# Attention in a macaron block: the copies out of PSUM move from ScalarE to VectorE

## The chip, the cores and the metric

The kernel runs on one core of one Trainium2 chip. The metric is the time of one execution on the device in microseconds. TensorE (PE) does the matmuls, VectorE (DVE) maxima and other work on whole tiles, ScalarE (ACT) exponentials and copies, GpSimd (POOL) small work, SyncE (SP) issues the transfers.

## What is computed

Two layers of a network over 2048 tokens of width 256. Each layer has a half-weighted feed-forward part, an attention with 16 heads of width 16, and the half-weighted feed-forward part again. Cut to the attention of the first layer:

```python
qkv = jnp.einsum('bsd,de->bse', x, W_qkv)
q, k, v = jnp.split(qkv, 3, axis=-1)            # then 16 heads of 16
attn = jnp.einsum('bhqd,bhkd->bhqk', q, k) / math.sqrt(HEAD_DIM)
attn = attn + alibi_bias(...) + causal_mask(...)
attn = jax.nn.softmax(attn, axis=-1)
y = jnp.einsum('bhqk,bhkd->bhqd', attn, v)      # then W_o
```

The second layer's attention is the same with rotary positions in place of the bias. The change touches the attention of both layers and nothing else.

## The kernel before

`attention_phase` (L921) runs once per layer. A **step** is one block of 512 queries and one group of four heads; there are 16 steps (`STEPS`, query block outermost), numbered 0 to 15. A step has 4, 8, 12 or 16 **units** of 128 keys, since a later block of queries sees more keys; `first[st]` is the first unit of step st. Each unit takes two **places** p, one for each pair of heads. So a step of the last query block has 32 places.

The five engines run queues written out by hand, and each waits on semaphores alone. At a place p:

- TensorE does `scores` (L1076: two score tiles, keys by queries, into one of three banks), then `max_products` (L1041: the same products the other way round, queries by keys, for the maxima of the step that comes next), then at some places `maxima_rows` or `output`, and last `values` of the place three earlier (L1096: probabilities times values, added up in bank `OB`).
- VectorE does `maxima` (L1159: the largest entry of two product banks), at the end of a step's maxima `finish_maxima`, and at `out_place` `normalise` (L1185: reciprocal of the sums and a multiplication).
- ScalarE does `exps` (L1249: two exponentials of score tiles), at `row_place` the copy `rows` (L1241), and when the last values matmul of a step is issued, at place 2 * first[st + 1] + 2, the copy `copy_out` (L1261).

Maxima run about a step ahead: `due(p)` says how many maxima are to be done before place p, which is one per place within a query block, and up to two per place where the block of queries changes. The maxima of step st end 8 places before the step begins. GpSimd then splits them into three bf16 parts (L1224 to L1234), two places later TensorE transposes these into rows (`maxima_rows`, L1115), the copy `rows` brings them from PSUM to SBUF (`ctt`, 12 partitions by 512), and SP's `rows` (L1297) sends them into the query tiles, six places ahead of the step's first score.

Products, row transposes and output transposes share a ring of two PSUM slots (`slot_bank`): TensorE waits in `open_slot` until the reader of the slot's former content is done. The counter `ring` of each reader follows TensorE's order. The finished output of a step lies in bank 7 (`OB`). `copy_out` waits for the step's last values matmul (`s.pv`) and for the output transposes of the step before (`s.ot`), and brings 128 by 512 fp32 to SBUF (`osb`). TensorE's first `values` of the next step, one place on, waits for that copy (`s.ose`, L1104), since it writes the same bank; one place later `output` transposes `osb`.

The lines of the steps that follow, on ScalarE:

```python
e.activation(ctt[:, :], psb[0:MROWS * HG, 0:BLK], ACT.Copy).then_inc(s.ctc, 1)      # L1247 rows
e.activation(pr[:, un % PB, h, off:BLK], g.ps[:, i % SB, off:BLK], ACT.Exp, ...)    # L1258 exps
e.activation(osb[:, :], g.ps[:, OB, :], ACT.Copy).then_inc(s.ose, 1)                # L1265 copy_out
```

Of the kernel before, what the change touches and what calls it, by code (L numbers as in the profile page):

```python
# [23 lines left out]
BF16 = mybir.dt.bfloat16  # L24
ALU = mybir.AluOpType
ACT = mybir.ActivationFunctionType
# [6 lines left out]
BLK = 512  # L33
# [9 lines left out]
HG = 4  # L43
# [8 lines left out]
MROWS = 3  # L52
# [9 lines left out]
def named(g, nc, prefix, names):  # L62

    sems = [nc.alloc_semaphore(name=f"{prefix}_{n}") for n in names.split()]
    g.sems += sems
    return namedtuple("Semaphores", names)(*sems)
# [854 lines left out]
def attention_phase(nc, g, name, rope, a, qx, splits, small):  # L921
# [7 lines left out]
    with ExitStack() as ctx:  # L929
        s = named(g, nc, name, names)  # L930

        def sb(n, shape, dt, c=ctx):
            return c.enter_context(nc.sbuf_tensor(f"{name}_{n}", shape, dt))
# [7 lines left out]
        ctt = sb("ct", [MROWS * HG, BLK], F32R)  # L941
# [4 lines left out]
        osb = sb("o", [P, BLK], F32)  # L946
        rinv = sb("rinv", [P, TPB, HG], F32)
        pr = sb("probs", [P, PB, HG, BLK], F32)
        SB, OB = 3, 7
# [3 lines left out]
        NS = len(STEPS)  # L953
        first = [0]
        mbase = [0]
# [3 lines left out]
        UNITS = first[-1]  # L959
        LAG, LEAD = 3, 4  # L960
        PLACES = 2 * UNITS + LAG
        AHEAD = (0, 0, 1, 1, 1, 1, 2, 2)
        EARLY = mbase[1] + 2


        def where(unit):

            st = max(i for i in range(NS) if first[i] <= unit)
            return st, unit - first[st]

        def maxima_place(st):

            return max(0, 2 * (first[st] - LEAD))

        def row_place(st):
            return maxima_place(st) + 2

        def out_place(st):

            return 2 * first[st + 1] + LAG + 1  # L980

        def due(p):

            for st in range(NS):
                end = maxima_place(st)
                if p < end:
                    begin = maxima_place(st - 1)
                    return mbase[st] + -(-(mbase[st + 1] - mbase[st]) * (p - begin) // (end - begin))
            return mbase[NS]

        def max_item(k):

            st = max(i for i in range(NS) if mbase[i] <= k)
            qb = STEPS[st][0]
            p, rest = divmod(k - mbase[st], TPB * (qb + 1))
            t, c = divmod(rest, qb + 1)
            return st, qb, p, t, c, BLK if c < qb else (t + 1) * P
# [5 lines left out]
        def key_tile(st, u):  # L1003
            qb = STEPS[st][0]
            return (TPB * qb + u, u * P) if u < TPB else (u - TPB, 0)
# [5 lines left out]
        def slot_bank(r):  # L1011
            return SB + 2 * (r % 2)

        def ahead(i):

            return range(sum(AHEAD[:i]), sum(AHEAD[:i + 1]))
# [137 lines left out]
        @block.vector  # L1154
        def _(e):
            ring = 0
            read = 0

            def maxima(k, bank=None):  # L1159
                nonlocal ring, read  # L1160
                st, qb, p, t, c, w = max_item(k)
                if bank is None:
                    bank = slot_bank(ring)
                    ring += 1
                e.wait_ge(s.amm, 2 * k + 2)
                e.tensor_reduce(mp[:, st % 2, 2 * p:2 * p + 2, t, c], g.ps[:, bank:bank + 2, 0:w], AX.X, ALU.max).then_inc(s.mx, 1)  # L1166
                read += 1
                if k + 1 == mbase[st + 1]:
                    finish_maxima(st)

            def finish_maxima(st):
                qb = STEPS[st][0]
                e.wait_ge(s.mx, read)
                if st:
                    e.wait_ge(s.cfin, st)
                e.tensor_reduce(cneg[:, :, :].rearrange("p h t -> p (h t)"),  # L1176
                                mp[:, st % 2, :, :, 0:qb + 1].rearrange("p h t c -> p (h t) c"), AX.X, ALU.max,
                                negate=True).then_inc(s.cm, 1)

            def first_maxima(i):  # L1180

                for k in ahead(i):
                    maxima(k, 0)

            def normalise(st):  # L1185
                nonlocal ring, read
                if st == 0:
                    kv.parts_stored(e)
                e.wait_ge(s.ot, st + 1)
                if st == NS - 1:  # L1190
                    e.wait_ge(s.mx, read)
                po = g.ps[:, slot_bank(ring), :].rearrange("p (t h w) -> p t h w", t=TPB, h=HG)
                e.reciprocal(rinv[:, :, :], po[:, :, :, HD]).then_inc(s.ri, 1)  # L1193
                e.wait_ge(s.ri, st + 1)
                yv = g.y[:, st * TPB:(st + 1) * TPB, :].rearrange("p t (h d) -> p t h d", h=HG)
                e.tensor_tensor(yv, po[:, :, :, 0:HD], rinv[:, :, :].unsqueeze(3).broadcast_to([P, TPB, HG, HD]),
                                ALU.mult).then_inc(s.mx, 1)
                ring += 1
                read += 1

            kv.vector(e, first_maxima)
            for k in range(mbase[1], EARLY):
                maxima(k)
            ring += 1
            for k in range(EARLY, due(0)):
                maxima(k)
            for p in range(PLACES):
                for k in range(due(p), due(p + 1)):
                    maxima(k)
                for st in range(1, NS):  # L1210
                    if p == row_place(st):
                        ring += 1
                for st in range(NS - 1):
                    if p == out_place(st):
                        normalise(st)
            normalise(NS - 1)
            e.wait_ge(s.mx, read)

# [17 lines left out]
        @block.scalar  # L1236
        def _(e):
            kv.scalar(e)
            ring = EARLY - mbase[1]

            def rows(st, bank):  # L1241

                e.wait_ge(s.ct, st + 1)
                if st:
                    e.wait_ge(s.cdma, 32 * st)
                psb = g.ps[:, bank, :].bitcast(BF16)
                e.activation(ctt[:, :], psb[0:MROWS * HG, 0:BLK], ACT.Copy).then_inc(s.ctc, 1)  # L1247

            def exps(un, half):  # L1249
                st, u = where(un)  # L1250
                off = key_tile(st, u)[1]
                for x in range(2):
                    h = 2 * half + x
                    i = 4 * un + h
                    e.wait_ge(s.st, i + 1)
                    if h == 0 and un >= PB:
                        e.wait_ge(s.pv, un - PB + 1)
                    e.activation(pr[:, un % PB, h, off:BLK], g.ps[:, i % SB, off:BLK], ACT.Exp,  # L1258
                                 scale=HD ** -0.5).then_inc(s.ex, 1)

            def copy_out(st):  # L1261
                e.wait_ge(s.pv, first[st + 1])
                if st:
                    e.wait_ge(s.ot, st)
                e.activation(osb[:, :], g.ps[:, OB, :], ACT.Copy).then_inc(s.ose, 1)  # L1265

            rows(0, slot_bank(ring))
            ring = due(0) - mbase[1] + 1
            for p in range(PLACES):
                if p < 2 * UNITS:  # L1270
                    exps(p // 2, p % 2)
                ring += due(p + 1) - due(p)
                for st in range(1, NS):
                    if p == row_place(st):
                        rows(st, slot_bank(ring))
                        ring += 1
                for st in range(NS - 1):
                    if p == out_place(st):
                        ring += 1
                    if p == 2 * first[st + 1] + LAG - 1:  # L1280
                        copy_out(st)
            copy_out(NS - 1)

        @block.sync
        def _(e):
# [295 lines left out]
```

## Time and profile before

| | |
|---|---|
| median of the runs shown (three) | 1806.38 us (1805.32 to 1822.72) |
| the profiled execution | 1802.62 us, of which the span is 1800.4 us |
| attention of the first layer, first exponential to last copy | 259.6 to 694.1 us of the span |
| attention of the second layer | 1134.2 to 1588.0 us of the span |

The span is the time from the first to the last instruction of one profiled execution. Busy time is the time in which an engine has an instruction at work. Names such as l_att_probs stand for both layers' tiles. A step's stretch is taken from its first exponential to the next step's; for step 13 of the first layer that is 577.91 to 618.50 us.

### The profile page before, as it was taken

To read this page: it belongs to the slowest core of one execution; us is meant where nothing else is said; L and a number is where in the kernel's file an instruction comes from. 1 tells how busy PE (TensorE), PEld (TensorE's weight loads), DVE (VectorE), ACT (ScalarE), POOL (GpSimd) and SP (SyncE) were. 2 spreads that over 40 slices of the span, in tenths; PEclk is the share of its full clock that TensorE was granted. 3 is DMA by queue.
4 is the path that set the end of the run, shared out by engine and by line. 5 is a ranking of instruction groups with operands and counts; after the bars stand their busy time and mean duration, and the time that the engine had idled before them with its cause. 6 is when DMAs were issued, how large, how long until landed. Compare 5 with 4: busy or idle time off the path is not lost. (4 is left out here: it accounts for less than half of the span.)

```text
span 1800.4 us, 33059 instructions
## 1 busy us (share of the span) xinstructions
PE 1556.4 (86%) x13324; PEld 972.3 (54%) x13324; DVE 1283.4 (71%) x1864; ACT 950.9 (53%) x1889; POOL 306.7 (17%) x326
## 2 busy tenths in 40 slices
PE   1598878989999999887799689899999999997996
PEld 0487744444434436676588567444444444366885
DVE  8655647888898832564599786687888988025996
ACT  3345324767777784454334222456686788733342
POOL 5333100000000000232043432000000000030433
PEclk9999869999999999898899888698999999788998
DMA  5000769100000000100100058640000000020000
GB/s 201 24 1 0 127 184 129 34 14 24 13 20 7 2 2 3 46 1 24 35 1 1 1 116 199 87 69 14 20 17 16 11 2 2 2 71 1 12 12 24
DMA packets 37857, 70.54 MB, mean 39 GB/s; under 512 B 5411, under 2 KB 13219, under 8 KB 36645
## 3 DMA queue, kind: packets, MB, share of 16 engines
q1 hardware_dynamic: 37716, 68.58, 16.8%
q8 instruction: 99, 1.62, 0.4%
q14 instruction: 42, 0.34, 0.1%
HBM read 48.90 MB, written 22.15 MB: 39 GB/s over the span
## 5 line engine op out<-in xcount | busy, mean ns | idle before, releaser
L1166 DVE TENSOR_REDUCE l_att_maxima<-psum 128x2 f32<-128x1024 f32 (+3 forms) x640 | 665.0, 1063 | 135.3 <-PE psum L1064 127.6
L1258 ACT ACTIVATE l_att_probs<-psum 128x512 f32<-128x512 f32 (+3 forms) x1280 | 605.6, 531 | 250.3 <-PE psum L1092 227.8
L1109 PE MATMUL psum<-l_att_probs,l_att_v 128*17 128x256 f32 (+2 forms) x4608 | 363.5, 389 | 1.2 <-ACT l_att_o L1265 0.9
L1092 PE MATMUL psum<-l_att_qt,l_kt 51*128 51x512 f32 (+6 forms) x1280 | 331.6, 470 | 7.5 <-ACT l_att_probs L1258 7.5
L1064 PE MATMUL psum<-l_kt,l_att_qt 59*128 59x512 f32 (+7 forms) x1280 | 285.2, 422 | 5.0 <-DVE l_att_maxima L1166 2.6
L1092 PEld LDWEIGHTS psum<-l_att_qt,l_kt 59*128 59x128 f32 (+1 forms) x1280 | 142.6, 194 | 174.0 <-ACT l_att_probs L1258 161.8
L1109 PEld LDWEIGHTS psum<-l_att_probs,l_att_v 128*17 128x17 f32 x4608 | 79.5, 96 | 150.5 <-issue 101.7
L1064 PEld LDWEIGHTS psum<-l_kt,l_att_qt 59*128 59x128 f32 (+1 forms) x1280 | 139.1, 199 | 19.5 <-DVE l_att_maxima L1166 17.4
L1228 POOL CAST l_att_crow<-l_att_cneg 128x16 bf16<-128x16 f32 x32 | 8.1, 252 | 812.6 <-DVE l_att_cneg L1176 812.6
L1061 PE MATMUL psum<-tri 64*128 64x128 bf16 x1024 | 89.1, 237 | 22.0 <-DVE l_att_maxima L1166 18.8
L1090 PEld LDWEIGHTS psum<-tri 64*128 64x128 bf16 x1024 | 33.7, 96 | 101.8 <-ACT l_att_probs L1258 65.6
L1090 PE MATMUL psum<-tri 64*128 64x128 bf16 x1024 | 82.4, 228 | 1.9 <-DMA l_att_qt<-l_att_ct 1.7
L1193 DVE RECIPROCAL l_att_rinv<-psum 128x16 f32<-128x16 f32 x32 | 8.0, 250 | 106.3 <-PE psum L1128 106.3
L1061 PEld LDWEIGHTS psum<-tri 64*128 64x128 bf16 x1024 | 35.8, 101 | 59.8 <-DVE l_att_maxima L1166 34.3
L580 POOL TENSOR_TENSOR ffn1b_hl<-ffn1b_abs,ffn1b_hh 128x512 fp32r<-128x512 f32 x32 | 51.7, 1643 | 84.6 <-ACT ffn1b_hh L438 84.6
L580 POOL TENSOR_TENSOR ffn1a_hl<-ffn1a_abs,ffn1a_hh 128x512 fp32r<-128x512 f32 x32 | 51.7, 1644 | 84.6 <-ACT ffn1a_hh L438 84.6
L136 POOL TENSOR_TENSOR rstd<-var,mhalf 128x4 f32<-128x4 f32 x24 | 24.7, 1027 | 224.8 <-DVE var L115 224.8
L361 PE MATMUL psum<-ffn0b_xh,w_ternary 128*128 128x512 f32 x128 | 53.1, 415 | 9.2 <-DVE ffn0b_h L485 7.8
L361 PE MATMUL psum<-ffn0a_xh,w_ternary 128*128 128x512 f32 x128 | 52.9, 413 | 9.1 <-DVE ffn0a_h L485 7.7
L361 PE MATMUL psum<-ffn1b_xh,wgu_h 128*128 128x512 f32 x128 | 51.5, 402 | 3.9 <-DVE ffn1b_xl L158 2.8
L361 PE MATMUL psum<-ffn1a_xh,wgu_h 128*128 128x512 f32 x128 | 51.3, 400 | 3.9 <-DVE ffn1a_xl L158 2.8
L372 PE MATMUL psum<-wdn_h,ffn1b_hh 128*128 128x256 f32 x128 | 38.8, 303 | 15.6 <-DVE x_resident L532 8.9
(205 smaller groups left out, 2914.5 us busy)
## 6 DMA issues: line engine op xcount, KB each, us to landing
l_kt<-qk_scratch SPq DMA_DIRECT2D x48, 256.0 KB, 10.6
qk_scratch<-l_att_kv_parts SPq DMA_DIRECT2D x22, 512.0 KB, 7.3
l_att_qt<-qk_scratch SPq DMA_DIRECT2D x168, 64.0 KB
qk_scratch<-y SPq DMA_DIRECT2D x10, 512.0 KB, 10.7
set_raw<-in_w_gu SPq DMA_DIRECT2D x2, 1024.0 KB, 6.4
x_resident<-in_x SPq DMA_DIRECT2D x1, 2048.0 KB, 15.4
y<-in_w_gu SPq DMA_DIRECT2D x1, 2048.0 KB, 8.1
raw_down<-in_w_dn SPq DMA_DIRECT2D x2, 1024.0 KB, 8.0
```

The lines of the kernel that those rows point to most:

```text
L136: e.tensor_tensor(g.rstd[:, :], g.var[:, :], g.mhalf[:, :], ALU.pow).then_inc(s.rstd, 1)
L361: ins = e.matmul(g.ps[:, slots[c] + half, :], w_up[w][:, k, col:col + P], xp[x][:, k, :], start=k == 0 and q == 0, stop=k == KD - 1 and q ...
L372: ins = e.matmul(g.ps[:, 6 + j // 2, (j % 2) * D:(j % 2 + 1) * D], hp[x][:, u, i, j * P:(j + 1) * P], w_dn[w][:, u * GCH + i, :], start=u ...
L580: e.tensor_tensor(hl[:, c // GCH, c % GCH, :], hs[:, c // GCH, c % GCH, :], hh[:, c // GCH, c % GCH, :].bitcast(F32), ALU.subtract).then_i ...
L1061: e.matmul(g.ps[:, bank + x, w - P:w], g.tri[half, (2 + m) * P:(3 + m) * P], g.tri[half, m * P:(m + 1) * P], start=m == 0, stop=False, ski ...
L1064: e.matmul(g.ps[:, bank + x, 0:w], qt[rows_of(x), pair, t * P:(t + 1) * P], g.kt[rows_of(x), pair, c * BLK:c * BLK + w], start=c < qb, sto ...
L1090: e.matmul(g.ps[:, i % SB, off:off + P], g.tri[rows, c * P:(c + 1) * P], g.tri[rows, (2 + c) * P:(3 + c) * P], start=c == 0, stop=False, s ...
L1092: e.matmul(g.ps[:, i % SB, off:BLK], g.kt[rows_of(x), hp, kt * P:(kt + 1) * P], qt[rows_of(x), hp, off:BLK], start=u >= TPB, stop=True, sk ...
L1109: ins = e.matmul(g.ps[h * VW:h * VW + HD + 1, OB, lo:hi], g.v[:, kt, STEPS[st][1] * HG + h, :], pr[:, un % PB, h, lo:hi], start=u == 0 and ...
L1166: e.tensor_reduce(mp[:, st % 2, 2 * p:2 * p + 2, t, c], g.ps[:, bank:bank + 2, 0:w], AX.X, ALU.max).then_inc(s.mx, 1)
L1228: e.tensor_copy(cr[:, 0], whole).then_inc(s.cp, 1)
L1258: e.activation(pr[:, un % PB, h, off:BLK], g.ps[:, i % SB, off:BLK], ACT.Exp, scale=HD ** -0.5).then_inc(s.ex, 1)
```

## The change

The copy `rows` and the copy `copy_out` are issued by VectorE, as `tensor_copy`, with the same waits and the same semaphores. On VectorE `rows` stands behind the maxima of its place, and `copy_out` behind the maxima, the rows and the `normalise` of its place. ScalarE is left with the exponentials, in a plain loop.

```diff
+            def rows(st):
+                nonlocal ring
+                e.wait_ge(s.ct, st + 1)
+                if st:
+                    e.wait_ge(s.cdma, 32 * st)
+                psb = g.ps[:, slot_bank(ring), :].bitcast(BF16)
+                e.tensor_copy(ctt[:, :], psb[0:MROWS * HG, 0:BLK]).then_inc(s.ctc, 1)
+                ring += 1
+
+            def copy_out(st):
+                e.wait_ge(s.pv, first[st + 1])
+                if st:
+                    e.wait_ge(s.ot, st)
+                e.tensor_copy(osb[:, :], g.ps[:, OB, :]).then_inc(s.ose, 1)
+
@@ VectorE's queue
             for k in range(mbase[1], EARLY):
                 maxima(k)
-            ring += 1
+            rows(0)
             for k in range(EARLY, due(0)):
                 maxima(k)
             for p in range(PLACES):
@@
                     maxima(k)
                 for st in range(1, NS):
                     if p == row_place(st):
-                        ring += 1
+                        rows(st)
                 for st in range(NS - 1):
                     if p == out_place(st):
                         normalise(st)
+                    if p == 2 * first[st + 1] + LAG - 1:
+                        copy_out(st)
+            copy_out(NS - 1)
             normalise(NS - 1)
@@ ScalarE's queue: rows and copy_out are taken out, and
-            for p in range(PLACES):
-                if p < 2 * UNITS:
-                    exps(p // 2, p % 2)
...
+            for p in range(2 * UNITS):
+                exps(p // 2, p % 2)
```

## Rows read from the trace of the kernel before

**Rows 1.** The page, part 1: engine, busy us, share of span, instructions.

```profile
PE 1556.4 (86%) x13324; PEld 972.3 (54%) x13324; DVE 1283.4 (71%) x1864; ACT 950.9 (53%) x1889; POOL 306.7 (17%) x326
```

**Rows 2.** Windows: stretch, its length, busy us by engine, granted clock, DMA share, GB/s.

```profile
577.91:618.50 40.59, 39.85 (x442) 16.55 (x440) 36.07 (x35) 32.87 (x67) 1.02 (x4) 1.00 0.01 2
657.60:693.52 35.92, 35.04 (x359) 13.92 (x358) 0.68 (x2) 31.21 (x67) 0.00 (x0) 1.00 0.01 1
1537.77:1587.45 49.68, 48.79 (x359) 15.03 (x358) 0.68 (x2) 32.19 (x67) 0.00 (x0) 0.62 0.00 1
398.90:402.30 3.40, 3.40 (x20) 1.15 (x16) 1.23 (x1) 1.94 (x4) 0.00 (x0) 0.50 0.03 7
```

**Rows 3.** Groups by line and shape: busy us, mean ns, idle before, and its releasers.

```profile
L1166 DVE TENSOR_REDUCE l_att_maxima<-psum 128x2 f32<-128x1024 f32 x448 | 538.2, 1224 | 92.9 <-PE psum L1064 90.0
L1258 ACT ACTIVATE l_att_probs<-psum 128x512 f32<-128x512 f32 x896 | 479.6, 596 | 135.2 <-PE psum L1092 113.2
L1265 ACT ACTIVATE l_att_o<-psum 128x512 f32<-128x512 f32 x32 | 19.0, 593 | 3.9 <-PE psum L1109 3.9
L1247 ACT ACTIVATE l_att_ct<-psum 12x512 fp32r<-12x512 bf16 x32 | 18.5, 577 | 19.0 <-PE psum L1119 19.0
```

**Rows 4.** Timeline, end of step 12: start, length, engine, line, idle before it.

```profile
580.72 1.23 DVE L1166 TENSOR_REDUCE l_att_maxima<-psum 128x2 f32<-128x1024 f32 x1
581.28 0.60 ACT L1265 ACTIVATE l_att_o<-psum 128x512 f32<-128x512 f32 x1
582.02 0.63 PE L1109 MATMUL psum<-l_att_probs,l_att_v 128*17 128x256 f32 x8
583.35 1.23 DVE L1166 TENSOR_REDUCE l_att_maxima<-psum 128x2 f32<-128x1024 f32 x1 [0.30 <-PE psum L1064]
```

**Rows 5.** Line L1265, who waited for it (us, times); page's group of score matmuls.

```profile
  PE psum L1109: 0.9, 3
...
L1092 PE MATMUL psum<-l_att_qt,l_kt 51*128 51x512 f32 (+6 forms) x1280 | 331.6, 470 | 7.5 <-ACT l_att_probs L1258 7.5
```

**Rows 6.** Timeline, first layer: last copy of rows, last copy of outputs.

```profile
651.75 0.57 ACT L1247 ACTIVATE l_att_ct<-psum 12x512 fp32r<-12x512 bf16 x1
652.23 1.05 ACT L1258 ACTIVATE l_att_probs<-psum 128x512 f32<-128x512 f32 x2
...
693.52 0.60 ACT L1265 ACTIVATE l_att_o<-psum 128x512 f32<-128x512 f32 x1 [1.18 <-PE psum L1109]
694.17 0.65 PE L1128 MATMUL psum<-consts,l_att_o 128*128 128x128 f32 x4 [0.72 <-ACT l_att_o L1265]
```

**Rows 7.** Groups by shape: other work of VectorE on 512 columns.

```profile
L235 DVE TENSOR_SCALAR set_scale<-psum 128x512 bf16<-128x512 f32 x12 | 8.2, 684 | 4.3 <-PE psum L223 4.3
...
L825 DVE CAST brow<-y 1x512 fp32r<-1x512 f32 x1 | 0.4, 417 | 0.0
...
L775 DVE SCALAR_TENSOR_TENSOR y<-psum,bqk,y 128x512 f32<-128x512 f32 x16 | 12.0, 749 | 15.1 <-PE psum L711 14.5
```

**Rows 8.** Timeline, VectorE behind the place of a copy of rows, step 12.

```profile
571.93 0.43 DVE L1166 TENSOR_REDUCE l_att_maxima<-psum 128x2 f32<-128x256 f32 x1 [0.56 <-PE psum L1064]
573.15 1.23 DVE L1166 TENSOR_REDUCE l_att_maxima<-psum 128x2 f32<-128x1024 f32 x1 [0.79 <-PE psum L1064]
```

**Rows 9.** Timeline, end of step 6, two maxima in the place.

```profile
386.26 1.22 DVE L1166 TENSOR_REDUCE l_att_maxima<-psum 128x2 f32<-128x1024 f32 x1
386.79 0.63 PE L1109 MATMUL psum<-l_att_probs,l_att_v 128*17 128x256 f32 x8
387.39 0.68 DVE L1166 TENSOR_REDUCE l_att_maxima<-psum 128x2 f32<-128x512 f32 x1
```

**Rows 10.** Timeline, behind the end of step 7: the output's transposes.

```profile
412.98 0.30 PE L1128 MATMUL psum<-consts,l_att_o 128*128 128x128 f32 x1 [0.23 <-DVE l_att_maxima L1166]
```

**Rows 11.** Timeline, end of step 2, where the rows' copy falls in too.

```profile
307.19 1.23 DVE L1166 TENSOR_REDUCE l_att_maxima<-psum 128x2 f32<-128x1024 f32 x1 [0.34 <-PE psum L1064]
308.88 0.63 PE L1109 MATMUL psum<-l_att_probs,l_att_v 128*17 128x256 f32 x8
```

More of the change, by code:

```diff
@@ L1238, in _ @@
             kv.scalar(e)
[L1239 to L1247, printed above, removed]
             def exps(un, half):
@@ L1259, in exps @@
                                  scale=HD ** -0.5).then_inc(s.ex, 1)
[L1261 to L1268, printed above, removed]
-            for p in range(PLACES):
-                if p < 2 * UNITS:
-                    exps(p // 2, p % 2)
[L1272 to L1282, printed above, removed]
+            for p in range(2 * UNITS):
+                exps(p // 2, p % 2)
         @block.sync
```

## Prediction

> **What bounds the kernel now.** The page comes first: TensorE is busy for 1556 of 1800 us, VectorE for 1283, ScalarE for 951 [rows 1]. By that ScalarE is far from being the bound, but the shares are means over stages, so the next view is the windows by step of the attention [rows 2]. A step of the last query block (32 places) takes 40.59 us; in it TensorE is busy 39.85, VectorE 36.07 and ScalarE 32.87, and every engine has about one item per place of 40.59 / 32 = 1.27 us. The groups by shape say why: a full maximum takes VectorE 1224 ns, two exponentials take ScalarE 2 x 596 ns [rows 3]. A full place costs VectorE and ScalarE nearly the 1.27 us that it costs TensorE, so order decides as much as load. Only the last step of each layer, in which no maxima are left, runs at ScalarE's pace (35.92 / 32 = 1.12 us per place, about two exponentials).
>
> Then the timeline where one step ends and the next begins. The reader is to see in [rows 4] that the copy of the finished outputs on ScalarE (581.28 to 581.88) waits for the step's last values matmul alone and is over when TensorE gets to the first values matmul of the next step (582.02, with no idle time noted before it). So the copy is just hidden. And VectorE is then in the middle of a maximum that runs from 580.72 to 581.95. The waits on the copy say the same: over all 32 copies, TensorE's values matmuls waited 0.9 us, three times [rows 5]. The copies are on no critical path as long as they start on time.
>
> **The change, part by part.** *Taken off ScalarE*: 32 copies of outputs at 593 ns and 32 of rows at 577 ns, 37.5 us of busy time [rows 3]. Nearly all of it is worth nothing: in a step of the last block ScalarE has 40.59 - 32.87 = 7.7 us without work [rows 2], and its exponentials set the pace only at the end of a layer. There one copy of rows stands between back-to-back exponentials (651.75, next at 652.23 [rows 6]), which gives back 0.48 us, less what TensorE's transposes take there; I take 0.4 per layer.
>
> *Put on VectorE*: the same 64 copies. The trace shows no copy of 512 fp32 columns out of PSUM on VectorE. The nearest row is an operation with one source, 128x512 fp32 out of PSUM: 684 ns; a CAST of as many columns that both reads and writes SBUF took 417 ns [rows 7]. I take 0.68, since the source is what it shares with the copy, and keep 0.42 as the lower bound and 0.75 as the upper (VectorE's dearest operation over 128x512 out of PSUM, with three sources, took 749 ns [rows 7]). The Trainium skill, "VectorE: DVE Perf Modes", section "Why PSUM operands drop a tier", says that an fp32 operand in PSUM holds an operation at one element per cycle; by that rule the 417 ns of the CAST are out of reach and the sum is the 16.0 us below, by the CAST's row alone it would be 6.4. No run here shows the copy itself yet.
>
> *Copies of rows, new place*: on VectorE behind the maximum of that place. In [rows 8] the maximum behind it starts at 571.93 after 0.56 us of idle time, so the one of the place ended at 571.37; that next one is short (0.43 us), and behind it VectorE idles for 0.79 us. A copy of 0.68 starts about 0.09 before the end of the instruction ahead of it (as maxima in a row do: 386.26 + 1.22 against 387.39 [rows 9]), so it ends at 571.96 and makes the short one 0.04 late, which the 0.79 us behind it swallow. The queue for the rows' transfers (SP) gets them later by less than a place, six places ahead of the scores that need them. I cost these at nothing; without that idle time each would cost up to 0.59. At the start of a layer nothing covers the first one: 0.1 more than ScalarE's 577 ns.
>
> *Copies of outputs, new place*: the expensive part. VectorE runs its queue in order, and the copy stands behind the maximum of its place. In [rows 4] it can start at 581.95 - 0.09 = 581.86, ends at 582.54, and TensorE hears of it 0.05 us later (as 693.52 + 0.60 against 694.17 [rows 6]): 582.59 instead of 582.02, **0.57 us late**. The values matmul holds TensorE's queue, and behind it stand the next scores, the next products and the transposes of the output. ScalarE waits for those scores and VectorE for those products (it idled 0.30 already before the maximum of 583.35 [rows 4]), so nobody works ahead, and the whole pipeline moves by the 0.57. Where VectorE is then back to back for some places, its chain starts from that late maximum too. So I take the shift as lost.
>
> By step of a layer, 16 copies of outputs:
> - Steps 3, 4, 5, 10 to 13, as in [rows 4]: 7 x 0.57 = 4.0.
> - Step 6, where two maxima fall in the place: the second ends at 387.48, the copy can end at 388.07, the values start at 388.12 instead of 386.79 [rows 9]: 1.33.
> - Steps 7 to 9: the same 0.57, but there TensorE's output transposes waited 0.23 us for a maximum, which now ends earlier beside TensorE's own work, so that some 0.2 is won back [rows 10]: 3 x 0.37 = 1.1.
> - Steps 0 to 2, where the rows' copy falls in the same place ahead of it: 308.42 + 2 x 0.59 + 0.05 = 309.65 against 308.88 [rows 11], 0.77. Three of these would be 2.3; two lie in a stretch where TensorE waits for other things as well, so the bounds are 0 and 2.3 and I take 1.7.
> - Steps 14 and 15, without a maximum ahead: only the longer copy, 2 x 0.09 = 0.2.
>
> Per layer 4.0 + 1.3 + 1.1 + 1.7 + 0.2 + 0.1 (first rows) - 0.4 (ScalarE's own pace) = 8.0; two layers **16.0 us**. With the copy at 0.42 the terms are 7 x 0.31, 1.07, 3 x 0.11, 0, 0, 0, -0.4, that is 3.2 per layer, 6.4 in all; with 0.75 and all 2.3 about 9.5 per layer, 19.
>
> The profiled execution took 1802.62 us (span 1800.4 and 2.2 around it): 1802.6 + 16.0 = 1818.6. The median of the runs shown is 1806.4, 3.8 above it, and the forecast is for a median: **1822.5 us**, 0.9% slower.
>
> **The rivals.** *A, the pipeline catches up* (no change): if TensorE makes up the 0.57 in the places behind a step's end, where queries meet only part of the keys and its work is short, only the ends of the layers are left: 0.2 + 0.1 - 0.4 and step 6, about 1.2 per layer, 1802.6 + 2.4 + 3.8 = 1809. For it: VectorE idles 0.30 there; against it: the idle time is a wait for TensorE itself.
>
> *B, ScalarE was the pace* (faster): TensorE's score matmuls name ScalarE's exponentials as what ended their idle time [rows 5]. If each copy delayed the exponentials and these the scores, 64 times 0.48 us come back, 31 us: 1806.4 - 31 = 1776. It decides only where ScalarE has no idle time behind a copy. Against it: that idle time is 7.5 us over all 1280 of them [rows 5], and ScalarE has 7.7 us without work in a step [rows 2].
>
> *C, TensorE's clock falls* (slower than forecast). The last step of the second layer shows the price: granted clock 0.62 on average and 49.68 us, against 35.92 at 1.00 in the first layer [rows 2], that is 13.8 us for (1 - 0.62) / 0.5 = 76% of the step, 37.8 us, at the lower level, 1.2 GHz: 0.37 us per us. Short falls stand elsewhere, as one of 3.4 us at the granted clock 0.50 in step 7 of the first layer [rows 2], 1.2 us by that price. New stalls of 0.6 to 1.3 us are such gaps in TensorE's work. If half of the 16 late ends from step 6 on, two layers counted, meet one such fall, 10 us come on top: 1832; with one last step more at the lower level 1846. The same last step without a fall would take 13.8 off. The Trainium skill, "TensorE: Matmul & The Clock Gate", section "HAM oscillation — how this bites in real kernels", tells of gaps in TensorE's work that throw it to the lower clock again and again; the two rows of the last step agree that one piece of code can run at either level.
>
> **How the numbers follow.** Forecast as summed (range of its own 1812 to 1826): 0.62. A: 0.14. B: 0.06. C: 0.18. About 1% is what a measurement of this kernel can tell from no change, here 1824.4. Of the forecast's own range two fifths lie above that, and nearly all of C: slower 0.62 x 0.42 + 0.18 = 0.44; B gives faster 0.06; the rest is 0.50. The range of 8 in 10 goes from A's 1809 to 1838, inside C, and leaves out B and the worst of C.
>
> **What would show it.** Right: copies of some 0.68 us on VectorE; at a regular end of a step the copy of outputs starts at the end of a maximum, and the first values matmul names it as what it waited for, with about 0.5 us of idle time on TensorE, some 24 times; a step of the last block takes 41.2 instead of 40.6 us; the last step stays at 35.9 where the clock is at 1.00; the maxima behind a copy of rows start within 0.1 us of their old distance. Wrong: a copy of 0.42; steps as long as before although TensorE waits (A); steps shorter than before, and ScalarE without idle time (B); more stretches at the lower clock (C).

## The result, and the profile after

The changed kernel takes 1835.86 us (median of four runs, 1832.39 to 1838.36) against 1805.85 for the kernel before (four runs beside them): a ratio of 1.0193, with an interval of 1.0155 to 1.023. It is slower by 30 us. Ratios, here and below, leave out runs over 1.5% above the fastest of their kernel (of these eight, the 1822.72 of the kernel before); by the medians of all runs it is 1.7%. The direction and the range were right, the size was not: 0.9% was forecast, 1.7 to 1.9% came.

The page of the changed kernel, part 1 and two groups of part 5 (columns as in [rows 1] and [rows 3]):

```profile
span 1832.7 us, 33059 instructions
...
PE 1574.7 (86%) x13324; PEld 984.4 (54%) x13324; DVE 1322.0 (72%) x1928; ACT 921.3 (50%) x1825; POOL 307.0 (17%) x326
...
L1109 PE MATMUL psum<-l_att_probs,l_att_v 128*17 128x256 f32 (+2 forms) x4608 | 368.2, 393 | 21.0 <-ACT l_att_probs L1266 10.5
...
L1198 DVE COPY l_att_o<-psum 128x512 f32<-128x512 f32 x32 | 21.8, 680 | 89.1 <-PE psum L1109 89.1
```

The values matmuls in the page of the kernel before:

```profile
L1109 PE MATMUL psum<-l_att_probs,l_att_v 128*17 128x256 f32 (+2 forms) x4608 | 363.5, 389 | 1.2 <-ACT l_att_o L1265 0.9
```

ScalarE is rid of 30 us of busy time against [rows 1], VectorE has 39 us more, and TensorE, with exactly as many instructions, is busy for 18 us longer. TensorE's idle time before its values matmuls has grown from 1.2 to 21.0 us. The copy takes VectorE 680 ns, the value that the forecast took. The line of the copy, with those who waited for it (us, times); its number in [rows 5] was 0.9 us in 3 waits:

```profile
who waited for it (us, times):
  PE psum L1109: 10.4, 12
  PEld psum L1128: 2.6, 2
  PE psum L1128: 1.6, 2
```

The timeline at the end of step 12, first layer, the place of [rows 4]:

```profile
595.37 2.48 DVE L1166 TENSOR_REDUCE l_att_maxima<-psum 128x2 f32<-128x1024 f32 x2
...
597.76 0.68 DVE L1198 COPY l_att_o<-psum 128x512 f32<-128x512 f32 x1
598.35 0.95 DVE L1166 TENSOR_REDUCE l_att_maxima<-psum 128x2 f32<-128x768 f32 x1
...
598.58 0.62 PE L1109 MATMUL psum<-l_att_probs,l_att_v 128*17 128x256 f32 x8 [0.66 <-ACT l_att_probs L1266]
```

The copy starts 0.09 before the end of the maximum ahead of it (597.85), ends at 598.44, and the first values matmul of the next step starts 0.14 behind that, after 0.66 us of idle time. The profile puts that wait down to ScalarE, but the copy ended last: the exponentials that this matmul reads, those of the place three earlier, had been over for more than 2 us. That is also why the list of waiters above shows only 12 of the late copies: by the idle times, the first values matmul of a step waits 0.45 to 1.35 us at 28 of the 30 places where one step follows another. The whole step is longer by the same 0.66. Windows of the changed kernel (columns as in [rows 2], whose first two rows are those of the same stretches before): step 13 and step 15 of the first layer, then the attention of either layer from its first exponential to its last copy:

```profile
593.80:635.05 41.25, 39.84 (x442) 16.55 (x440) 37.13 (x37) 31.97 (x65) 1.02 (x4) 1.00 0.01 3
674.59:710.62 36.03, 35.05 (x359) 13.89 (x358) 1.37 (x3) 30.82 (x65) 0.00 (x0) 1.00 0.01 2
...
261.65:710.62 448.97, 421.35 (x4626) 188.01 (x4622) 348.94 (x380) 302.33 (x640) 15.18 (x60) 0.96 0.15 26
1153.38:1620.62 467.24, 438.59 (x4626) 191.25 (x4622) 348.87 (x381) 303.48 (x640) 15.19 (x60) 0.90 0.15 23
```

And the attention of both layers in the kernel before:

```profile
259.62:693.52 433.90, 414.19 (x4626) 184.37 (x4622) 330.87 (x350) 316.00 (x671) 15.06 (x60) 0.98 0.16 27
1134.15:1587.44 453.29, 433.93 (x4626) 188.63 (x4622) 331.28 (x350) 317.11 (x670) 15.11 (x60) 0.91 0.15 24
```

The two layers are longer by 15.1 and 13.9 us, and the granted clock is lower in both (0.96 for 0.98, 0.90 for 0.91). In these stretches of the two profiled executions, 34 us more stand at the lower of the clock's two levels, 1.2 GHz. So the loss has two parts: copies that come late, and a clock that falls more often. The experiments take them apart.

How the clock moves this kernel must be known first. The unchanged kernel, run 55 times beside the experiments, took 1785.6 to 1827.1 us, with a median near 1807 on each of three chips. Each run's mean granted clock gives its time at the lower level: (1 - clock) / 0.5 of the span. A straight line through the 55 pairs is time = 1705 us + 0.387 us for each us at the lower level (correlation 0.98). Below, "direct" is what a kernel's mean time is above that line, and the clock's part is 0.387 times its additional time at the lower level. Kernel before: 263 to 275 us of it by chip, on average 267.

### The profile page after: what moved, and what is told of

It reads as the page before. It is cut to its first block and busy times, and to the rows that moved or that the text cites. A ratio compares the mean times of both kernels' runs of the same rounds, so it can differ in the third digit from the quotient of the medians.

```text
span 1832.7 us, 33059 instructions
## 1 busy us (share of the span) xinstructions
PE 1574.7 (86%) x13324; PEld 984.4 (54%) x13324; DVE 1322.0 (72%) x1928; ACT 921.3 (50%) x1825; POOL 307.0 (17%) x326
## 5 line engine op out<-in xcount | busy, mean ns | idle before, releaser
L1266 ACT ACTIVATE l_att_probs<-psum 128x512 f32<-128x512 f32 (+3 forms) x1280 | 605.8, 532 | 328.8 <-PE psum L1092 305.8
L1109 PE MATMUL psum<-l_att_probs,l_att_v 128*17 128x256 f32 (+2 forms) x4608 | 368.2, 393 | 21.0 <-ACT l_att_probs L1266 10.5
L1064 PE MATMUL psum<-l_kt,l_att_qt 59*128 59x512 f32 (+7 forms) x1280 | 289.4, 430 | 4.3 <-DVE l_att_maxima L1166 2.0
L1198 DVE COPY l_att_o<-psum 128x512 f32<-128x512 f32 x32 | 21.8, 680 | 89.1 <-PE psum L1109 89.1
```

What stands on the lines that cost most here:

```text
L1064: e.matmul(g.ps[:, bank + x, 0:w], qt[rows_of(x), pair, t * P:(t + 1) * P], g.kt[rows_of(x), pair, c * BLK:c * BLK + w], start=c < qb, sto ...
L1109: ins = e.matmul(g.ps[h * VW:h * VW + HD + 1, OB, lo:hi], g.v[:, kt, STEPS[st][1] * HG + h, :], pr[:, un % PB, h, lo:hi], start=u == 0 and ...
L1198: e.tensor_copy(osb[:, :], g.ps[:, OB, :]).then_inc(s.ose, 1)
```

## The experiments

| kernel | median us | ratio, interval | us at the lower level | direct, us |
|---|---|---|---|---|
| e7: the change again | 1837.24 | 1.0160 (1.0101 to 1.0219) | 307 | 14 |
| e1: outputs only | 1829.95 | 1.0151 (1.0042 to 1.0261) | 287 | 15 |
| e2: rows only | 1808.80 | 0.9997 (0.9946 to 1.0047) | 272 | 0 |
| e3: late copy on ScalarE | 1823.77 | 1.0091 (1.0040 to 1.0142) | 277 | 10 |
| e4: short copy on VectorE | 1819.74 | 1.0118 (1.0000 to 1.0236) | 284 | 5 |
| e5: change, waits filled | 1835.45 | 1.0109 (1.0021 to 1.0196) | 273 | 19 |
| e10: change, copy ahead of maxima | 1834.73 | 1.0150 (1.0090 to 1.0209) | 302 | 12 |
| e8: before, last step filled | 1804.73 | 0.9958 (0.9911 to 1.0004) | 237 | 7 |
| e11: the same, thinner | 1797.00 | 0.9980 (0.9949 to 1.0011) | 231 | 4 |
| e12: e8 and more filling | 1806.61 | 1.0001 (0.9971 to 1.0032) | 252 | 8 |

From step 7 on, a step that runs wholly at the full clock repeats within 0.03 us from one execution of the change to the next, so one profile of each kernel is enough there. Totals of four runs (e1, e4, e5, e7, e10) leave the direct column uncertain by several us; the others have 10 or 12.

### Which of the two copies it is

e1 moves `copy_out` alone (its whole part of the diff, `rows` stays on ScalarE), e2 moves `rows` alone.

> Only the copy of outputs moves to VectorE; the rows stay on ScalarE. Late copy (the copy waits behind a maximum, the next values matmul waits for it, and TensorE's clock falls more often for it): nearly the whole loss, 1826 to 1838 us, a regular end of a step (step 12, 40.59 us before) 0.65 us longer. Rows' slots (the ring's slot is read later): about 1815. Load (VectorE's 40 us of added work as such): half the loss, about 1820.

> Only the rows move to VectorE; the copy of outputs stays on ScalarE. Late copy: no loss, 1800 to 1808 us, step 12 at 40.6 us. Rows' slots: 10 us or more above before, longer steps 6, 7, 10 and 11. Load: half the loss, about 1820.

Step 12 of the first layer, window of e1:

```profile
547.94:589.18 41.24, 39.83 (x442) 16.55 (x440) 36.56 (x36) 32.43 (x65) 1.02 (x4) 1.00 0.05 12
```

and of e2:

```profile
539.97:580.57 40.60, 39.86 (x442) 16.54 (x440) 36.64 (x36) 32.43 (x66) 1.02 (x4) 1.00 0.04 13
```

The outputs' copy alone brings all of the 0.66 us (41.24 as in the change), the rows' copy nothing, although it puts slightly more on VectorE (36.64 against 36.56). From step 7 on every step of e2 without a fall of the clock lies within 0.03 us of before, but for step 14, which is 0.25 shorter in both layers: that is what ScalarE gets back. In total e2 can't be told from the kernel before, and e1 has the whole direct loss of the change (15 and 14 us).

### Is it VectorE, or the lateness?

e3 leaves the copies on ScalarE and puts a second copy of the outputs, into a tile that nobody reads, ahead of the real one. Nothing is put on VectorE; the copy is late by one copy.

```diff
+                e.activation(junk[:, :], g.ps[:, OB, :], ACT.Copy)
                 e.activation(osb[:, :], g.ps[:, OB, :], ACT.Copy).then_inc(s.ose, 1)
```

> The kernel before, with a copy of the same 128x512 out of PSUM into a spare tile ahead of each copy of outputs, both on ScalarE. VectorE is untouched. Late copy: the copy ends 0.49 us later, 582.37 in place of 581.88 in step 12, the next values 0.40 us later; a regular step is 0.4 us longer, and with the transitions and some clock falls 1812 to 1824 us. Rows' slots and load: no change but ScalarE's own, 1806 us.

Timeline of e3, end of step 11:

```profile
549.19 0.60 ACT L1266 ACTIVATE l_att_junk<-psum 128x512 f32<-128x512 f32 x1
...
549.68 0.59 ACT L1267 ACTIVATE l_att_o<-psum 128x512 f32<-128x512 f32 x1
...
550.42 0.63 PE L1110 MATMUL psum<-l_att_probs,l_att_v 128*17 128x256 f32 x8 [0.48 <-ACT l_att_o L1267]
```

Its window of step 12:

```profile
545.81:586.90 41.09, 39.87 (x442) 16.55 (x440) 36.07 (x35) 33.38 (x67) 1.02 (x4) 1.00 0.04 12
```

The real copy starts 0.49 later, TensorE waits 0.48, and the step grows by 0.50 (41.09 against 40.59). VectorE is as busy as in [rows 2] (36.07). A late copy costs its lateness whichever engine makes it; what VectorE adds is that its queue makes the copy late, and 0.09 us of length.

e4 is the change with the copy cut to 128 of 512 columns; the other columns of the outputs are left out.

```diff
-                e.tensor_copy(osb[:, :], g.ps[:, OB, :]).then_inc(s.ose, 1)
+                n = BLK if st == 0 else P
+                e.tensor_copy(osb[:, 0:n], g.ps[:, OB, 0:n]).then_inc(s.ose, 1)
```

> The changed kernel with the copy of outputs on VectorE cut from 512 to 128 columns (from the second step of a layer on the other columns of the outputs are left out). The copy should take 0.28 in place of 0.68 us. Late copy: the values are 0.17 in place of 0.57 us late, so a regular step is 0.26 us longer than before (0.66 less 0.40), 1810 to 1822 us in all. Load: VectorE loses 13 of its 39 us, about 1825.

The line of that copy (minimum, median and maximum ns):

```profile
L1199 DVE COPY l_att_o<-psum x32: 268/281/669, 279.6 to 1600.5; 128x128 f32<-128x128 f32 x30, 128x512 f32<-128x512 f32 x2
```

The window of step 12 in e4:

```profile
546.24:587.11 40.87, 39.87 (x442) 16.55 (x440) 36.78 (x37) 31.96 (x64) 1.00 (x4) 1.00 0.04 12
```

The copy is shorter by 0.40 us (0.281 for 0.680), and the step by 0.38 (40.87 for 41.25). What is left, 0.28 over the kernel before, is the later start (0.58: 581.86 for 581.28 in [rows 4]) less the 0.31 by which this copy is shorter than ScalarE's 593 ns. Behind the copies of steps 7 to 9 it is 0.03 to 0.08 instead of 0.45. So a regular late copy costs its place in the queue plus its length, without any cover. This shuts out rival A.

### The copy ahead of the maxima

e10 is the change with `copy_out` issued ahead of the maxima of its place.

```diff
+                for st in range(NS - 1):
+                    if p == 2 * first[st + 1] + LAG - 1:
+                        copy_out(st)
                 for k in range(due(p), due(p + 1)):
                     maxima(k)
```

> The changed kernel with the copy of outputs on VectorE ahead of the maximum of its place in place of behind it. Late copy: the copy ends in time for the values (581.96 against 582.02 in step 12), but the maximum of the place starts 1.1 us later, and TensorE's output transposes and products wait for it one place on: a regular end still costs 0.5 to 1 us, 1825 to 1840 us. If the order on VectorE were of no matter: as the changed kernel. If the late copy alone costs: back to 1806 to 1812 us.

Timeline of e10, end of step 12:

```profile
595.34 0.69 DVE L1198 COPY l_att_o<-psum 128x512 f32<-128x512 f32 x1 [0.59 <-PE psum L1109]
...
595.95 3.21 DVE L1166 TENSOR_REDUCE l_att_maxima<-psum 128x2 f32<-128x1024 f32 x3
...
596.18 0.63 PE L1109 MATMUL psum<-l_att_probs,l_att_v 128*17 128x256 f32 x8
...
597.22 0.19 PEld L1064 LDWEIGHTS psum<-l_kt,l_att_qt 59*128 59x128 f32 x2 [0.21 <-DVE l_att_maxima L1166]
...
598.18 0.63 PE L1128 MATMUL psum<-consts,l_att_o 128*128 128x128 f32 x4 [0.46 <-DVE l_att_maxima L1166]
```

The values matmul no longer waits (596.18, 0.15 behind the copy's end). But now VectorE stands idle for 0.59 until the outputs are finished, the maxima behind come late, and TensorE's products and output transposes wait for those (0.21 and 0.46). From this copy to the next it takes 41.39 us, where the change takes 41.25 and the kernel before 40.60. The stall was moved, not removed: VectorE has 36 us of maxima in a step of 40.6 us, and the time that it stands and waits for the outputs is missing for them.

### The clock's part

The change again, beside e5, e8 and e10:

> The changed kernel itself once more, on this chip, as the measure for the others: 1830 to 1840 us, granted clock about 0.918, a regular step 0.65 us longer than before.

It agrees: 1837.24 us, 307 us at the lower level (the four runs of the changed kernel above: 300), against 267 before (275 in the runs beside e7). That is 32 to 40 us more, by 0.387 some 12 to 15 us of the 30; the 14 us direct are the other half.

Where does the clock fall? The change lets the copy of step 6 (two maxima ahead of it) come latest. Timeline of the changed kernel there, some 84 places into the first layer:

```profile
397.32 0.68 DVE L1198 COPY l_att_o<-psum 128x512 f32<-128x512 f32 x1
...
398.14 0.63 PE L1109 MATMUL psum<-l_att_probs,l_att_v 128*17 128x256 f32 x8 [1.35 <-DVE l_att_o L1198]
...
400.83 1.04 PE L1128 MATMUL psum<-consts,l_att_o 128*128 128x128 f32 x4 [1.20 <-DVE l_att_maxima L1166]
401.81 1.06 PE L1109 MATMUL psum<-l_att_probs,l_att_v 128*17 128x256 f32 x8
```

TensorE waits 1.35 us for the copy and 1.20 us for the next maxima, and the eight values matmuls that took 0.63 then take 1.06. Not all of that is new: in the kernel before, the values do not wait here, but the same transposes wait 0.85 us. Timeline of the kernel before:

```profile
389.48 0.63 PE L1128 MATMUL psum<-consts,l_att_o 128*128 128x128 f32 x4 [0.85 <-DVE l_att_maxima L1166]
```

Window of the changed kernel, from those transposes on:

```profile
400.89:404.31 3.42, 3.42 (x28) 1.80 (x32) 1.68 (x4) 0.66 (x2) 0.00 (x0) 0.50 0.02 5
```

The same place in e7, second layer, where the fall (from 1294.2) lasts 27.3 us. Its window of step 7 has 34.84 us; before, at the full clock, it is 23.94:

```profile
1285.59:1320.43 34.84, 31.80 (x254) 13.57 (x252) 23.62 (x26) 14.72 (x32) 1.01 (x4) 0.62 0.06 17
```

Over all profiled executions, the clock fell within a place or two of this one in 8 of 8 layers of the change, e1, e7 and e10 (there behind the late maxima), for 3.4 to 27.3 us; in one layer of two in e3 and one of two in e4, where TensorE waits 0.28 and 0.96 us for the copy; in none of the 8 layers of before, e2, e8 and e11, where it is on time (nor in the two of e12, where idle matmuls fill the wait for the maxima as well). In the change, e1, e7 and e10 these falls last 20 us per execution on average, of the 20 to 40 us by which their time at the lower level lies above 267. (The fall of 3.4 us in [rows 2] stands in the same step, but seven places later.) e5 fills the waits: the changed kernel with pairs of idle matmuls, whose result nobody reads, in TensorE's queue ahead of the first values of a step and ahead of the row and output transposes where the block of queries changes.

```diff
+                            for x in range(2):
+                                e.matmul(g.ps[:, (2 * p + 2) % SB, 0:cols], g.kt[rows_of(0), hp, kt * P:(kt + 1) * P],
+                                         qt[rows_of(0), hp, 0:cols], start=True, stop=True, skip_group_check=True)
```

> The changed kernel with idle matmuls on TensorE (one to two pairs of 51x512, 0.4 to 0.9 us, into the score bank that is free) where it waits: ahead of the first values matmul of each step, and ahead of the transposes of rows and outputs where the block of queries changes. If the part of the loss that the late copies do not explain (about 13 us) comes from TensorE's clock falling in those waits: 1820 to 1826 us, mean granted clock up from 0.918 to 0.925 or more, steps 2 to 7 and 11 without low stretches. If the falls do not come from these waits: 1836 us or more, clock as before.

Timeline of e5 at that place (L1143 is the filler):

```profile
392.59 1.08 PE L1143 MATMUL psum<-l_att_qt,l_kt 59*128 59x512 f32 x4
...
394.11 0.62 PE L1109 MATMUL psum<-l_att_probs,l_att_v 128*17 128x256 f32 x8 [0.44 <-DVE l_att_o L1217]
...
396.80 0.63 PE L1128 MATMUL psum<-consts,l_att_o 128*128 128x128 f32 x4 [0.29 <-DVE l_att_maxima L1185]
```

The window of step 7 in e5:

```profile
387.49:413.19 25.70, 24.39 (x266) 11.75 (x264) 22.77 (x26) 14.70 (x32) 1.00 (x4) 1.00 0.07 20
```

The copy still stands behind two maxima, but TensorE's idle time is down to 0.44 and 0.29, and the clock holds, here and in the second layer: 25.70 us against 27.27 in the change. So at this place it is TensorE's waits that bring the fall, as far as the two layers of one execution can show it. In total e5 gains nothing that can be told, and its forecast of 1820 to 1826 us failed: the median is 1835.45, with the clock at 0.920 to 0.922 in three runs and at 0.938 in the fourth (1812.6 us). Its profile shows other falls in the second layer (37.5 us in steps 2 and 3, and 10.2, 6.8 and 6.8 us in steps 6, 12 and 14), and the filler costs time of its own (step 10 of the first layer takes 34.06 us, in the change 33.77; 19 us direct against 14). Why the clock falls at those other places is open.

### What the clock is worth in the kernel before

e8 and e11 leave the copies on ScalarE and fill the last step of each layer, in which TensorE has no products left, with one idle pair per place into a free slot, of 256 columns in e8 and 128 in e11. e12 is e8 with the filling of e5 where the block of queries changes.

```diff
+                if row_place(NS - 1) + 2 <= p < 2 * UNITS:
+                    last_fill(p)
```

> The kernel before with one idle pair of matmuls of 51x256 in each place of the last step of a layer (from place 284), where no products for maxima are left. If the low clock of the last step (37 us at 0.50 in the second layer) comes from TensorE's thinner work there: the last step takes 36 to 37 us in both layers at a clock of 1.00, 1790 to 1800 us in all. If not: 1807 us or more, the last step of a layer still falls.

> The kernel before with a thinner idle pair in the last step of a layer (51x128 in place of 51x256 in each place). If the thinner pair still holds the clock: the last step takes 36 to 37 us in both layers (38.1 with the wider pair), 1790 to 1803 us in all, faster than the kernel before. If it is too thin: one or both last steps fall to 49 us as before, about 1808 us.

> The kernel before with the wider idle pairs in the last step (51x256) and idle pairs (51x512) ahead of the transposes of rows and outputs where the block of queries changes, where TensorE waits for VectorE. If the falls of the kernel before in steps 6 and 7 come from these waits: none there, last steps at 38.1 us, 1785 to 1800 us. If they come from elsewhere: as with the last step's pairs alone, 1800 to 1806 us.

Windows of the last step in e11, both layers:

```profile
660.77:697.90 37.13, 36.38 (x423) 16.89 (x420) 0.68 (x2) 32.14 (x65) 0.00 (x0) 1.00 0.01 1
1538.63:1577.10 38.47, 37.69 (x423) 17.11 (x420) 0.68 (x2) 32.10 (x65) 0.00 (x0) 0.96 0.01 2
```

In the second layer the step takes 38.47 us at 0.96 instead of the 49.68 at 0.62 of [rows 2]; in the first, where the clock held anyway, the filler costs 1.2. With the wider pair (e8) both last steps take 38.0 us at 1.00; the forecast for either kernel was 36 to 37. The medians of e8 and e11 lie 4 and 8 us below the kernel before, and e11's 12 runs spread over 18 us where before's 23 spread over 37. But the intervals of both ratios reach past 1, so neither is shown to be faster, and the 1790 to 1800 us forecast for e8 were missed. By the table the filler itself costs 4 to 7 us. More filling (e12) is no better: 252 us at the lower level over its 12 runs, where e8 has 237. Its profiled execution, with 1824.41 us one of its four longest, has no fall in steps 6 and 7 of the first layer but 15.8 us in step 6 of the second, so its forecast of none there held in one layer only.

## Why the prediction was right or wrong

**What bounds the kernel: right.** Order, not load, decided. With ScalarE 30 us lighter and VectorE 39 us heavier, a regular step was set by the sum of neither: with the rows' copies on VectorE (e2), step 12 is as long as before.

**Price of the copy: right.** 0.68 was taken, 0.680 measured; the row of the TENSOR_SCALAR out of PSUM was the right neighbour, and the 417 ns of the CAST are out. The rule of the Trainium skill, "VectorE: DVE Perf Modes", section "Why PSUM operands drop a tier", by which an fp32 operand in PSUM holds an operation at one element per cycle, agrees with that. From 128 to 512 columns the copy grows by 0.40 us, 1.04 ns for each column.

**Copies of rows: right.** Nothing lost, in e2 and in the change. ScalarE's gain at the end of a layer was put at 0.4 and is 0.25 (e2, step 14).

**Copies of outputs: right in place and mechanism, too small in size: 8.2 us over the terms of this table instead of 6.3.** Per layer, in steps without a fall of the clock or with as much of it as before (the copy of step s lengthens step s + 1):

| copy of step | forecast, us | measured, us |
|---|---|---|
| 3, 4 | 0.57 each | 0.74, 0.73 |
| 11, 12 | 0.57 each | 0.66, 0.65 |
| 7, 8, 9 | 0.37 each | 0.45, 0.47, 0.45 |
| 10 | 0.57 | 1.00 |
| 6 | 1.33 | 1.64 |
| 2 | 0.77 | 0.87 |
| 13, with ScalarE's gain of 0.4 | 0.17 | 0.45 |
| 14 | 0.09 | 0.11 |

Some 0.09 of each is the handover to TensorE. The forecast took 0.05 from a transpose in [rows 6]; but [rows 4] held the right figure, a copy over at 581.88 and the values matmul at 582.02, 0.14 (the kernel before has 0.14 to 0.15 at 27 of its 30 such places). With it the working gives 582.68, 0.66 late, to the hundredth what was measured. For step 10 the pattern of [rows 4] was used without a look at its own place. There VectorE is in a row of maxima and behind TensorE. Timeline of the changed kernel, second layer:

```profile
1418.23 1.22 DVE L1166 TENSOR_REDUCE l_att_maxima<-psum 128x2 f32<-128x1024 f32 x1
...
1419.36 0.68 DVE L1198 COPY l_att_o<-psum 128x512 f32<-128x512 f32 x1
...
1420.19 0.63 PE L1109 MATMUL psum<-l_att_probs,l_att_v 128*17 128x256 f32 x8 [1.01 <-DVE l_att_o L1198]
```

The copy of step 5, forecast at 0.57, can be read from step 6 of the first layer, with one fall of 3.4 us in each: 26.00 us in e1 and e7, 25.41 and 25.42 in e8 and e11, 0.59. The copies of steps 0 and 1 were forecast at 0.9 together and cost next to nothing: steps 0 to 2 of the second layer, with 25.6 to 25.9 us at the lower level, took 47.9 to 48.1 us in before, e2, e8 and e11, and 48.2 and 48.0 in the change and e7. That is luck, since here the bounds 0 and 2.3 were all that the forecast had, and too much here made up for too little elsewhere. By the steps the sum is some 9 us per layer, 18 in all; the attention's 29.0 us less 0.387 times 34 us leave 15.9 in the two profiled executions; the straight line gives 15 and 14 for e1 and e7; 16.0 was forecast.

**Rivals A and B: wrong, as weighted.** Behind a regular end nothing is caught up (e3, e4); behind the copies of steps 7 to 9 TensorE waits 0.61 us and the step grows by 0.45, the part won back that the sum had. Without the copies ScalarE idles more, not less: its exponentials wait 328.8 us, before 250.3, and e2 gives back 0.25 a layer.

**Rival C: it happened, on top of the sum.** This is the step that failed. The clock was held to be another case with 0.18, and put at nothing in the sum. But the sum itself had new waits of 1.3 us in each layer, and [rows 2] showed a kernel whose clock falls already. With such waits certain, falls were to be expected here, and their mean belonged in the sum; the 10 us that rival C itself worked out would have made it 1832. Measured were 32 to 40 us more at the lower level, at 0.387 some 12 to 15 us, with which the forecast would have stood at 1835 to 1838. The price from the last step, 0.37, was good. That falls come at the worst waits is shown for one place of each layer (8 of 8 against none of 8 with the copy on time, none of 2 with the waits filled); of the rest of the additional time at the lower level only the amount is known, and its cause stays open.

**Chances: one was misread.** Two fifths of the forecast's own range, 1812 to 1826, were put above 1824.4; by an even spread it is 1.6 of 14 us, one ninth.

## What to carry to other kernels

A copy out of PSUM that frees a bank for TensorE belongs on the engine whose queue is empty when the data are ready: of the 0.66 us that a regular copy cost here, 0.09 is its greater length and the rest its place behind a 1.2 us maximum, and doing it ahead of the maximum only moved the stall. Work each late release out from its own place, with the handover that the same pair of engines shows there. Where a change puts waits of 1 us and more into a stream of matmuls whose clock already falls at times, as here, put the falls into the sum, not into a rival.

## What the runs showed of the hardware

One unchanged kernel took 1785.6 to 1827.1 us, 2.3% apart, and nearly all of that was TensorE's granted clock (0.942 in the fastest, 0.913 in the slowest). A profile of it is one draw: the fall in the last step of the second layer lasted 34 to 38 us in the profiles of before, the change, e1 to e5 and e7, and was absent in e10's, where that stretch was 13.7 us shorter than before's. In e11's profile, with an idle pair of matmuls in each place, 3.4 us of that step were at the lower level.
